# Four chunks of edges per step in the two aggregation passes of a graph network kernel

**Profile.** The page is one execution under the profiler, slowest core; times in us unless marked ns, Lnnn a source line. Parts: engine busy times, 40 slices in busy tenths (PEclk is TensorE's granted clock), DMA queues, the critical chain, the costliest instruction groups (busy, mean ns, idle before and its releaser), DMA issues.

```text
span 14080.5 us, 139769 instructions
## 1 busy us (share of the span) xinstructions
PE 6652.9 (47%) x23193; PEld 5117.8 (36%) x23193; DVE 7031.2 (50%) x27244; ACT 1056.2 (8%) x2772; POOL 9010.9 (64%) x9482
## 2 busy tenths in 40 slices
PE   2444444444444444444444444443666666444544
PEld 1333333333333333333333433321255554333433
DVE  5555555555555555555544443321256665444545
ACT  1000011111111111111100000010200000000001
POOL 6666666666666666666666666666356666666665
PEclk9555555555555555555555555555765555555655
DMA  4111111111111211111111111144542222111112
GB/s 114 46 46 46 46 46 46 46 46 46 46 46 46 62 47 46 46 46 46 46 46 46 46 50 46 46 132 149 202 131 67 67 67 64 46 46 46 44 46 56
DMA packets 574386, 863.08 MB, mean 61 GB/s; under 512 B 164972, under 2 KB 406376, under 8 KB 561016
## 3 DMA queue, kind: packets, MB, share of 16 engines
q0 software_dynamic: 303136, 621.43, 17.4%
q1 hardware_dynamic: 208888, 106.10, 2.6%
q10 hardware_dynamic: 61536, 126.61, 2.4%
HBM read 682.97 MB, written 170.50 MB: 61 GB/s over the span
## 4 chain that ended last, share of the span: by engine, by line
PE 24%; another core or an unknown queue 24%; issue 24%; DVE 18%; SPq 8%; DVEq 1%; ACT 0%; POOL 0%; DMA 0%; ACTq 0%; POOLq 0%
PE bank L739 21%; DVE base L1390 5%; SPq L513 3%; DVE O L1382 3%; PE bank L788 2%; SPq L528 2%; SPq L368 1%; DVE base L1253 1%; DVE base L1256 1%; DVE bank L1246 1%; SPq L529 1%; DVE base L1248 1%; DVE base L1250 1%; DVE base L1542 1%
## 5 line engine op out<-in xcount | busy, mean ns | idle before, releaser
L739 PE MATMUL bank<-rings,O 128*128 x20496 | 5877.1, 446 | 6670.5 <-issue 2929.3
L599 POOL DMA_INDIRECT rings<-gather_table,walk x6250 | 5932.6, 949 | 3120.2 <-issue 1703.8
L739 PEld LDWEIGHTS bank<-rings,O 128*128 128x128 f32 x20496 | 4641.1, 313 | 7894.0 <-issue 7855.2
L1390 DVE TENSOR_TENSOR base<-base,bank 128x128 f32 x6444 | 1843.1, 286 | 4367.5 <-remote 2589.7
L625 POOL DMA_INDIRECT rings<-typed_rows,base x2581 | 2457.9, 952 | 1510.4 <-SPq L529 815.5
L1542 DVE TENSOR_TENSOR base<-base,bank 128x129 f32 x3804 | 1101.0, 289 | 1770.9 <-remote 844.4
L1382 DVE TENSOR_SCALAR O<-iota_f,walk 128x128 f32<-128x128 f32 x6444 | 1947.1, 302 | 0.7
L1479 DVE TENSOR_SCALAR O<-iota_f,tabs 128x128 f32<-128x128 f32 x3804 | 1372.3, 364 | 2.2
L903 ACT COPY bank<-base 128x256 f32<-128x256 f32 (+1 forms) x921 | 334.3, 363 | 5591.6 <-DVE base L1256 3154.7
L613 POOL DMA_INDIRECT rings<-typed_rows,base x544 | 515.3, 947 | 308.3 <-issue 164.0
L788 PE MATMUL bank<-work,held 128*128 128x512 f32 x784 | 476.9, 740 | 438.5 <-issue 274.5
(11 more groups left out here) (183 smaller groups left out, 1686.3 us busy)
## 6 DMA issues: line engine op xcount, KB each, us to landing
rings<-gather_table,walk POOLq DMA_INDIRECT x6250
typed_rows<-work ACTq DMA_DIRECT2D x66, 1024.0 KB
rings<-typed_rows,base POOLq DMA_INDIRECT x3125
early_rows<-rings SPq DMA_DIRECT2D x68, 512.0 KB
rings<-early_rows SPq DMA_DIRECT2D x544, 64.0 KB
typed_rows<-base ACTq DMA_DIRECT2D x32, 1024.0 KB
gather_table<-work SPq DMA_DIRECT2D x15, 448.0 KB
residual<-work SPq DMA_DIRECT2D x14, 448.0 KB
```

What stands on the lines that cost most here:

```text
L599: pool.indirect_dma_start(ring3[:, n % SLOTS, 0:D], None, tabs_d[p], rows_at(src_t[:, n:n + 1])) \
L739: pe.matmul(to[:, 0:width], O[:, o, :], rings[:, bass.ds(slot * HW, width)], start=True, stop=True).then_inc(step_summed[p], 1)
L1390: dve.tensor_tensor(y, y, of[:, 0:D], ALU.add).wait_op(step_summed[p], s + 1, "sem-ge") \
```

**Timings so far.**

| what | value |
|---|---|
| measured time | 11951.22 us |
| span of the profiled execution | 14080.5 us |
| TensorE matmul busy | 6652.9 us (47%) |
| VectorE busy | 7031.2 us (50%) |
| GpSimd busy | 9010.9 us (64%) |
| gathers of passes one and two (line 599), first and last start | 187.0 and 9225.2 us |
| gathers of pass three (lines 613 and 625), first and last start | 9241.8 and 14017.1 us |

**Task.**

```python
# first layer, on h = relu(layernorm(x))
deg = segment_sum(ones(E), dst, N)
norm = rsqrt(deg)[src] * rsqrt(deg)[dst]          # 0 where deg is 0
out = h
for _ in range(2):                                # passes one and two
    h = segment_sum(h[src] * norm[:, None], dst, N)
    out = out + h
x = x + out / 3
# second layer, on h = relu(layernorm(x)): pass three
W = einsum('tb,bio->tio', alpha, weight)
h_all = einsum('ni,tio->tno', h, W)
deg = segment_sum(edge_weight, src, N)
msgs = h_all[edge_type, dst] * (edge_weight / maximum(deg[src], 1e-12))[:, None]
g = layernorm(segment_sum(msgs, src, N)) * gamma + beta + bias + h @ w_self
x = x + g
```

**Patch.** In passes one and two a step now takes four chunks, 782 groups of four with the last one short of three, for one node block: 782 + 97 = 879 steps a pass. Four matmuls accumulate in one bank, one VectorE instruction makes the four one-hots of 128x512, and one addition goes to `Y`. A block boundary now makes a whole group of four be stepped again. The ring's 32 slots become 8 of four chunks; SyncE waits for four landings and frees four slots at a time. The side work keeps four slots per step and is executed four slots in a row. The edges are loaded so that four consecutive chunks share a row of the transposed layout; the prologue lays out the one-hot's columns in 7 spans of 128 steps instead of 26 of 128. The lead of the one-hots is 2 steps, was 4. Pass three's steps are as before.

```diff
-    LEAD, SUM_BANKS = 4, 3
-    STEPS = CHUNKS + EXTRA
-    SPANS = -(-STEPS // P)
+    LEAD, SUM_BANKS = 2, 3
+    SUP = 4
+    SC = -(-CHUNKS // SUP)
+    SUP_STEPS = SC + EXTRA
+    VSTEPS = SUP * SUP_STEPS
+    SPANS = -(-SUP_STEPS // P)
...
+    SUP_SLOTS = SLOTS // SUP
+    SUP_BEHIND = 1
...
+            def relay_supers(p):
+
+                for k in range(CREDIT // 16):
+                    sp.sem_inc(landed[p], 16)
+                for k in range(SC):
+                    sp.wait_ge(rows_gathered[k % SUP_SLOTS * SUP], landing_of[p][k])
+                    sp.sem_inc(landed[p], 1)
+                    m = k - SUP_BEHIND
+                    if 0 <= m < SC - SUP_SLOTS:
+                        if m % HELD == 0:
+                            held = several_words(mybir.EngineType.SP, ends[0], m // HELD)
+                        sp.wait_ge(step_summed[p], field(held, m) + (m + 1))
+                        sp.sem_inc(slot_free[p], 1)
...
                 for n in range(CHUNKS):
-                    after(pool, slot_free[p], n - SLOTS + 1)
-                    pool.indirect_dma_start(ring3[:, n % SLOTS, 0:D], None, tabs_d[p], rows_at(src_t[:, n:n + 1])) \
-                        .then_inc(rows_gathered[n % SLOTS], 16)
+                    at = natural_column(n)
+                    if n % SUP == 0:
+                        after(pool, slot_free[p], n // SUP - SUP_SLOTS + 1)
+                    pool.indirect_dma_start(ring3[:, n % SLOTS, 0:D], None, tabs_d[p], rows_at(src_t[:, at:at + 1])) \
+                        .then_inc(rows_gathered[n % SLOTS // SUP * SUP], 16)
...
+            def super_step(p, s, to):
+
+                if s % HELD == 0:
+                    word[0] = several_words(mybir.EngineType.PE, words[0], s // HELD)
+                left = field(word[0], s)
+                due = left + (s + 1 - N_BLOCKS + CREDIT)
+                slot = (due + (-CREDIT - 1) % SUP_SLOTS) % SUP_SLOTS
+                pe.wait_ge(onehot_ready[p], s + 1)
+                pe.wait_ge(landed[p], due)
+                for q in range(SUP):
+                    mm = pe.matmul(to[:, 0:D], O[:, s % LEAD * SUP + q, :],
+                                   rings[:, q * HW:][:, bass.ds(slot * (SUP * HW), D)],
+                                   start=q == 0, stop=q == SUP - 1)
+                mm.then_inc(step_summed[p], 1)
...
-                def onehot(s):
-                    dve.tensor_scalar(O[:, s % LEAD, :], iota_f[:, :], rel_t[:, s:s + 1], None, ALU.is_equal) \
+                def onehots(s):
+                    at, o = rel_column(SUP * s), s % LEAD * SUP
+                    dve.tensor_tensor(O[:, o:o + SUP, :], iota_f[:, :].unsqueeze(1).to_broadcast([P, SUP, P]),
+                                      wide(rel_t[:, at:at + (SUP - 1) * P + 1:P]), ALU.is_equal) \
                         .then_inc(onehot_ready[p], 1)
...
-                for s in range(STEPS if p == 0 else CHUNKS):
-                    y_step(s, bank[s % SUM_BANKS])
...
+                for s in range(SUP_STEPS if p == 0 else SC):
+                    y_step(s, bank[s % SUM_BANKS])
+                    if p == 0 and s > SC and (s - SC) % GB == 0:
+                        table(1, dinv2, (s - SC) // GB - 1, (s - SC) // GB)
+                    next_onehots(s)
+                    for v in range(SUP * s, SUP * (s + 1)):
+                        side(v)
```

More of the change, by code:

```diff
@@ L104, in build @@
     REST = CHUNKS - WHOLE * P
+    SUP = 4
+    SC = -(-CHUNKS // SUP)
+    SUP_STEPS = SC + EXTRA
+    VSTEPS = SUP * SUP_STEPS
+    SUP_TILES = WHOLE // SUP
+    SPANS = -(-SUP_STEPS // P)
     GB = 7
@@ L141, in build @@
     assert E % P == 0 and D == P and 0 < REST < P and GROUPS * GB == N_BLOCKS
+    assert WHOLE % SUP == 0 and SPANS == SUP_TILES + 1 and SC > SUP_SLOTS and SUP * P <= 512
     assert GROUPS % 2 == 0 and N_BLOCKS % 2 == 0 and EXTRA <= P and LC == REST and TYPES == 16
@@ L174, in build @@
     assert len(move_at) == 2 * len(moves)
-    combine_at = sort_from + len(slots) + 16 - STEPS
+    combine_at = sort_from + len(slots) + 16 - VSTEPS
     table_at = combine_at + TYPES * BASES + 8
     turn_at = {}
-    for m in range(2, SPANS):
-        for part, at in enumerate((8, 12, 16, 20, 24)):
-            turn_at[0, P * (m - 2) + at] = (part, 0, m)
+    for m in range(1, SPANS):
+        for part, at in enumerate((8, 16, 24, 32, 40)):
+            turn_at[0, SUP * P * (m - 1) + at] = (part, 0, m)
     group_at, at = {}, table_at
@@ L246, in build @@
         key_tmp = [work[:, (56 + 2 * k) * P:(58 + 2 * k) * P] for k in range(2)]
+        sel_rest = work[:, 56 * P:(56 + SUP) * P].rearrange("p (q f) -> p q f", f=P)
         low = 2 * NATW
@@ L271, in build @@
         reach, sel = sb("reach", [P, P]), sb("sel", [P, 2, P])
+        rest_back = sb("rest_back", [P, SUP])
         spare = sb("spare", [1, P])
@@ L295, in build @@
         end_w, mask_p = work[0:NATC, 6784:6784 + P // 4].bitcast(U16), work[0:NATC, 6816:6819].bitcast(I32)
+        end_rest = work[0:NATC, 6820:6820 + P // (4 * SUP)].bitcast(U16)
         SUMS, AHEAD = 6, 3
         x1 = [walk[:, a:a + GW].rearrange("p (b f) -> p b f", f=P)
-              for a in [k * GW for k in range(3)] + [NATW + k * GW for k in range(3)]]
+              for a in [0, GW] + [NATW + k * GW for k in range(3)] + [2 * GW]]
         xin = [a.rearrange("p (b f) -> p b f", f=P) for a in
@@ L423, in build @@
             for n in range(CHUNKS):
-                if p < 2 or n not in early_at:
+                if p < 2:
+                    filled[n % SLOTS // SUP * SUP] += 16
+                    landing_of[p][n // SUP] = filled[n % SLOTS // SUP * SUP]
+                elif n not in early_at:
                     filled[n % SLOTS] += 16
@@ L434, in key_unit, with first_step, column, natural_column @@
             return slice(0, P if 2 * u < WHOLE else REST), cols
-        def first_step(p, n):
-            if p < 2:
-                return n
+        def first_step(n):
             first, step = at_piece[piece_of(n)]
             return step + n - first
-        def column(p, n):
-            return n if p < 2 else piece_of(n) * GC + n - at_piece[piece_of(n)][0]
+        def column(n):
+            return piece_of(n) * GC + n - at_piece[piece_of(n)][0]
+        def natural_column(n):
+            if n >= WHOLE * P:
+                return n
+            tile, row, q = n // (SUP * P), n // SUP % P, n % SUP
+            return (tile * SUP + q) * P + row
+        def rel_column(v):
+            s, q = divmod(v, SUP)
+            return (s // P * SUP + q) * P + s % P
         def span_number(p, g, m):
@@ L468, in tiles_in @@
                 sp.dma_start(to[0:REST, full:NATW], of[full * P:E].rearrange("(p e) -> p e", e=P)).then_inc(loaded, 16)
-                sp.dma_start(to[:, 0:full].rearrange("p (t e) -> p t e", e=P),
-                             of[0:full * P].rearrange("(t p e) -> p t e", p=P, e=P)).then_inc(loaded, 16)
+                sp.dma_start(to[:, 0:full].rearrange("p (t e) -> p t e", e=SUP * P),
+                             of[0:full * P].rearrange("(t p e) -> p t e", p=P, e=SUP * P)).then_inc(loaded, 16)
             def x_in(g):
@@ L493, in _ @@
             sp.wait_ge(ends_ready, 1)
-            sp.dma_start(ends[0][:, :].rearrange("o (t c) -> o t c", c=P // 2), end_w[:, :]).then_inc(row_loaded, 16)
+            sp.dma_start(ends[0][:, 0:SUP_TILES * P // 2].rearrange("o (t c) -> o t c", c=P // 2),
+                         end_w[SUP - 1:WHOLE:SUP, :]).then_inc(row_loaded, 16)
+            sp.dma_start(ends[0][:, SUP_TILES * P // 2:SUP_TILES * P // 2 + P // (2 * SUP)],
+                         end_rest[WHOLE:WHOLE + 1, :]).then_inc(row_loaded, 16)
             for g in range(GROUPS):
@@ L543, in _ @@
                     tiles_in(nat_w, ew, load[3])
-                    sp.wait_ge(row_loaded, 16)
-                relay(p)
+                    sp.wait_ge(row_loaded, 32)
+                relay_supers(p)
             for k in range(BATCHES):
@@ L555, in _ @@
                 sp.wait_ge(early_stored[k], 16 * ((BATCHES - k + STAGES - 1) // STAGES))
-            sp.wait_ge(row_loaded, 32)
+            sp.wait_ge(row_loaded, 48)
             for k in range(3):
@@ L713, in turn_part @@
                         .then_inc(blocks_made, 1)
+                elif part == 3 and p == 0:
+                    pe.wait_ge(sel_made, n + 1)
+                    for q in range(SUP):
+                        to = bank[3][:, q * P:(q + 1) * P]
+                        chosen = [(dst_a[:, (t * SUP + q) * P:(t * SUP + q + 1) * P], sel[:, k, :]) for k, t in sources]
+                        if m == SUP_TILES:
+                            chosen.append((dst_a[:, WHOLE * P:NATW], sel_rest[:, q, :]))
+                        pe.matmul(to, minus_p[0:EXTRA, :], reach[0:EXTRA, :], start=True, stop=False)
+                        for i, (chunks, picked) in enumerate(chosen):
```

(114 more changed lines are left out.)

26 lines of the change are left out of this document (13 added, 13 removed).

**After the run.** The edit cost 1.2% of the run time.

The changed kernel takes 12094.43 us (median of 4 runs, 12082.58 to 12111.53) against 11951.28 us before. The ratio is 1.0121, interval 1.0109 to 1.0133: slower by 143 us, where 10900 us was forecast.

The account below looks back on a forecast made before the run. With slot waits gone, GpSimd's gather pace was to bound passes one and two: 6250 x 1.25 = 7813 us instead of 9053, a gain of 1240, scaled to 1050. 11951 - 1050 gives 10900 us, range 10450 to 11420.

Parts of the forecast that it names:

- GpSimd issues a gather in 1.25 us when nothing stops it: Passes one and two: a gather takes 0.949 us plus about 0.30 us of issue, 1.25 us a chunk.
- The steps need 1.35 us each, so the ring fills and GpSimd waits 1363.5 us for SyncE: Passes one and two: steps at 1.35 us are slower than gathers, so GpSimd waits 1363.5 us for free slots.
- The 10 us of TensorE's pauses: Passes one and two: TensorE pauses 4.53 and 5.82 us around a load of block numbers, some 10 us every 16 steps.
- Scaled by 0.849, the 1240 us are 1050 us: Whole kernel: measured time is 0.849 of the profiled span, so the profiled gain of 1240 us becomes 1050 us.
- The rival of a smaller gain, 500 us: Passes one and two: unprofiled word loads much cheaper, gathers not, so a smaller stall and some 500 us gain; no chance given.
- The loads of block numbers fall to a quarter, and the ring covers them; TensorE has room: Passes one and two: 10 us of loads in some 73 us of gathering; four chunks take 2.4 us of matmul against 5.0.
- The one-hots and additions shrink too, but lie beside the path: Passes one and two: one-hots (1947.1 us) and additions shrink, but were not counted as gain.
- The strongest way to a slower kernel, a ring run full by side work in runs of four: Transposes and sorting hold TensorE and VectorE, ring fills more often: 0.05 us a chunk, 12250 us; slower given 0.03.

**Why the prediction was wrong.**

**The main cause.** The kernel was already bound by GpSimd's issue of gathers, so larger steps had nothing to give back, and the wide one-hot instruction lengthened the gathers. The kernel has 9473 indirect gathers (98 in the prologue, 6250 in passes one and two, 3125 in pass three) at 0.944 to 0.95 us plus 0.30 us, 1.25 us each: 11841 us of the 11951 us measured before the change. With steps of four chunks but the one-hots made by four small `tensor_scalar` instructions, the kernel took 11942.82 us against 11943.21 us of the unchanged kernel on the same chip. With the wide one-hot instruction it took 12094.43 us, in runs in which the kernel before took 11951.28 us, and the mean gather rises from 946 to 970 ns: 6063.6 - 5912.0 = 151.6 us, where the spans of the two profiled executions differ by 151.2 us. With the wide instruction reading one of its two operands from PSUM, all else of its shape and count kept, it took 11937.17 us. With the same reads cut into four instructions of 128x128, both tensors in SBUF, it took 11954.35 us. The loss is therefore caused by a long VectorE instruction that reads two tensors from SBUF while GpSimd starts a gather. That this happens at a shared SBUF read port is what the Trainium skill says (page "SBUF — State Buffer", section "Who interferes with whom"); the runs show the dependence on the operand's memory, not the port itself.

**"GpSimd issues a gather in 1.25 us when nothing stops it": right.** After the change all but two of the 6250 gathers of passes one and two follow the last one after 0.30 us of issue.

**"The steps need 1.35 us each, so the ring fills and GpSimd waits 1363.5 us for SyncE": the step that failed.** The wait was in the profile of the kernel before, but not in the kernel. In that one execution SyncE's semaphore and register records, with medians of 17 and 55 ns, took up to 1.4 us, 3313 of them over 0.6 us, 2347 us in all. In a kernel with the same steps of one chunk and the same SyncE program, changed only in the one-hots, those records took 17 and 53 to 87 ns, the span was 11999.7 us, and no gather waited for a slot longer than its usual 0.3 us. Pass three is a second witness: its code was not changed, and from the first to the last start of its gathers it took 4775 us in the profile of before (9241.8 to 14017.1) and 3922 us after the change (8147.2 to 12069.6). The 10 us of TensorE's pauses that the forecast put to a load of block numbers, 4.53 and 5.82 us, came in the same disturbed execution and were no measure of the loads: the two pauses end at 3026.84 and 3033.87 us, and TensorE's loads there start at 3003.45, 3027.17 and 3052.27 us, so the first pause was over before the load began. In the undisturbed execution with steps of one chunk the pause at a load is 1.60 us at the median, which makes (16 x 0.73 + 1.6) / 16 = 0.83 us a step (an estimate), well under the 1.25 us of a gather. Why that one execution was disturbed was not found.

**"Scaled by 0.849, the 1240 us are 1050 us": wrong in kind.** A profiled execution that is 2129 us longer than the timed runs can't be scaled evenly: the excess sat in SyncE and in what waited for it, while a gather that was not stopped took 1.25 us in it as everywhere. The sum to make was the other one, all 9473 gathers times 1.25 us against the measured time. It leaves 110 us for all waits, prologue and end of the kernel, and so no gain of 1050 us. The rival of a smaller gain, 500 us, saw that the stall might be smaller unprofiled, but not that it was nil.

**"The loads of block numbers fall to a quarter, and the ring covers them; TensorE has room": right, and worth nothing,** since the ring covered them before as well.

**"The one-hots and additions shrink too, but lie beside the path": wrong for the one-hots.** VectorE's time is beside the path, but which operands it reads is not. One instruction of 0.70 us, in place of four of 0.30 us, holds a gather that starts under it by up to 0.52 us; the holds cost 160.2 us over 1758 instructions. Nothing in the forecast asked whether VectorE and GpSimd could meet.

**The strongest way to a slower kernel, a ring run full by side work in runs of four: wrong mechanism.** GpSimd waits for no slot after the change, and with the small one-hots all this grouping cost nothing.

**What to carry to other kernels.**

Before a stall in a profile is priced, compare the profiled span with the timed runs, and check the sum of the engine that cannot be hurried: its count of instructions times their undisturbed period. If that alone is nearly the measured time, there is no room in it for the stalls. Beside an engine so bound, a VectorE instruction with two SBUF tensors should be short, or have one operand in PSUM; merging such instructions into a wide one can cost more than it saves.

**What the runs showed of the hardware.**

- An indirect gather that starts 0.04 us or more after a `tensor_tensor` with both operands in SBUF, and while this runs with more than 0.127 us left, ends 0.817 us after that instruction does; it takes up to 1.47 us instead of 0.944. If the VectorE instruction starts later than the gather, or less than 0.03 us before it, the gather is not held, and the VectorE instruction takes up to 0.76 us instead of 0.684. With one of the two operands in PSUM neither is longer: 163 gathers met such an instruction and took 0.95 us at most, and the instructions took 0.67 to 0.69 us. The share of gathers met depends on how the two engines fall in phase: 0.091 us for each wide instruction in the changed kernel (160.2 / 1758), 0.041 us in the kernel before with wide one-hots (65.8 / 1612).
- Cut into instructions of 128x128 the same reads cost 11.5 us instead of 151. A hold is bounded by the length of the instruction less 0.127 us and less the 0.04 us before it sets in, and the chance of it shrinks with the length too.
- `tensor_scalar` of 128x128 with one SBUF tensor and a per-partition scalar from SBUF holds gathers as well: all 40 gathers that started at least 0.09 us after one, with at least 0.15 us of it left, ended 0.817 us after it. At 0.28 us of length this comes to 6.1 us over 7032 instructions, and the mean gather stays at 946 ns. A long `tensor_scalar` was not run. The Trainium skill, page "SBUF — State Buffer", section "Who interferes with whom", counts `tensor_scalar` among the operations that can take the shared ports in a two-port mode; the trace agrees that it can hold GpSimd, and no run shows in which mode it ran.
- One profiled execution was longer than the timed ones by 2129 us on 11951, with 2347 us in one engine's register and semaphore records of over 0.6 us, while the gathers of the same execution keep their 0.949 us.
